# Weight splitting of one expert moved from the scan to the expert tiles

## The diff under test

The weights of the experts 0 to 2 instead of 0 to 3 are split in the scan, four pieces a chunk instead of five, at the steps 3, 10, 17 and 24 of a chunk's 32 instead of 3, 9, 15, 21 and 27. Before, the chunks 1 to 6 had five pieces each and chunk 7 had two; now the chunks 1 to 6 have four each. The late pieces go from 32 to 40, still four a tile from tile 2 on; the tiles from which the experts may run at the earliest (STARTS) go from 0, 0, 0, 0, 7, 9, 11, 13 to 0, 0, 0, 7, 9, 11, 13, 15.

```diff
-        FIRST_LATE = 4
+        FIRST_LATE = 3
         LATE_PER_STEP, LATE_STEP = 4, 2
         E_TILES, E_CHUNK = 8, 4
         STARTS = [0] * FIRST_LATE + [PIECES // LATE_PER_STEP * k + LATE_STEP + 5 for k in range(EXPERTS - FIRST_LATE)]
...
-        PER_CHUNK = 5
+        PER_CHUNK = 4
 
         def piece_slot(k):
 
-            return 3 + 6 * k
+            return 3 + 7 * k
```

## The computation

```python
h = level_emb[levels] * 0.15                    # 32 x 128 tokens, 256 wide
h = h + attn(layernorm(h))                      # selective scan, 16 states
h = h + ffn(layernorm(h))

def ffn(x):                                     # 8 experts, 2 a token
    N = 4096; C = int(1.25 * N / E * K)         # 1280
    top_v, top_i = top_k(softmax(x @ router_w.T), 2)
    for k in range(2):
        pos = running count of the tokens that chose this expert as choice k
        keep = pos < C                          # later ones are dropped
        ...
        h = gelu(einsum('ech,ehf->ecf', expert_in, w1))
        y = einsum('ecf,efh->ech', h, w2)
        out = out + y[slot] * gate * keep
```

## The kernel as it stood

| | |
|---|---|
| measured, median of three | 920.84 us |
| profiled execution | 919.34 us, span 917.6 us |
| busy over the span | TensorE 702.3, VectorE 589.1, GpSimd 498.2, ScalarE 472.0 us |
| stretch 341 to 388 us, scan (47 us) | VectorE 39.05, GpSimd 38.64, TensorE 36.42, ScalarE 23.40 us |
| stretch 597 to 907 us, tiles (310 us) | TensorE 302.88, ScalarE 175.88, VectorE 124.28 us |
| chain that ended last | TensorE 59%, VectorE 21%, ScalarE 8%, issue 8% |

### Profiler output for the unedited kernel

How to read it: one execution, slowest core, us unless ns; L and a number is a source line. 1 busy time by engine, 2 the same in 40 slices (tenths; PEclk the granted TensorE clock), 3 DMA queues, 4 the chain that set the end, 5 groups by cost and what they waited for, 6 DMA issues and landing times.

```text
span 917.6 us, 17820 instructions
## 1 busy us (share of the span) xinstructions
PE 702.3 (77%) x5348; PEld 453.6 (49%) x5349; DVE 589.1 (64%) x1148; ACT 472.0 (51%) x791; POOL 498.2 (54%) x426
## 2 busy tenths in 40 slices
PE   3143668785876768676785778799999999999992
PEld 1011123231322324123241556688888888888882
DVE  5998789878697886978879273665543333333330
ACT  3243346645546554565634827367755555555550
POOL 3377678855978879688796406342222333222222
PEclk9995569686877868778777898989999999999997
DMA  6999801201121121211201223355533333332222
GB/s 209 279 269 272 216 12 33 60 12 47 41 68 50 36 68 56 64 43 34 65 24 43 66 70 79 86 149 141 152 61 48 48 49 52 48 51 47 47 23 23
DMA packets 63984, 74.30 MB, mean 81 GB/s; under 512 B 5895, under 2 KB 57646, under 8 KB 63664
## 3 DMA queue, kind: packets, MB, share of 16 engines
q1 hardware_dynamic: 51632, 57.90, 22.8%
q0 software_dynamic: 12288, 15.58, 10.2%
HBM read 31.44 MB, written 43.52 MB: 82 GB/s over the span
## 4 chain that ended last, share of the span: by engine, by line
PE 59%; DVE 21%; ACT 8%; issue 8%; DMA 1%; SPq 1%; POOL 0%; POOLq 0%; ACTq 0%; DVEq 0%
PE bank L1792 6%; PE ybank L1711 6%; PE bank L1794 6%; PE bank L1793 6%; DVE weights L1224 5%; PE pre L1724 4%; PE pre L1817 3%; PE pre L1818 3%; PE pre L1816 3%; PE ybank L1816 3%; PE ybank L1817 3%; PE ybank L1818 3%; PE bank L1653 2%; ACT arena L866 2%; PE bank L1692 2%
## 5 line engine op out<-in xcount | busy, mean ns | idle before, releaser
L764 POOL DMA_INDIRECT out<-arena x64 | 102.8, 1606 | 227.5 <-DVE arena L1523 205.7
L742 POOL TENSOR_TENSOR weights<-weights,arena 128x512 f32<-128x512 f32 x128 | 181.9, 1422 | 44.3 <-DVE weights L1230 28.7
L1792 PE MATMUL bank<-arena,weights 128*128 128x256 f16 x512 | 142.4, 278 | 15.4 <-issue 7.3
L937 ACT ACTIVATE arena<-bank 128x512 f32<-128x512 f32 x128 | 76.4, 597 | 133.5 <-PE bank L1794 129.2
L1504 DVE SCALAR_TENSOR_TENSOR arena<-arena 128x512 f16<-128x512 f32 x128 | 87.5, 691 | 85.7 <-ACT arena L941 85.5
L1793 PE MATMUL bank<-arena,weights 128*128 128x256 f16 x512 | 141.9, 277 | 0.0
L1794 PE MATMUL bank<-arena,weights 128*128 128x256 f16 x512 | 141.5, 276 | 0.0
L866 ACT ACTIVATE arena<-bank 128x504 f32<-128x504 f32 x100 | 59.3, 593 | 106.4 <-PE bank L1653 103.5
L1224 DVE TENSOR_TENSOR_SCAN weights<-arena,bank 128x512 f32<-128x512 f32 x58 | 70.2, 1210 | 57.2 <-issue 32.5
L1653 PE MATMUL bank<-arena 64*128 64x256 f16 x256 | 59.9, 322 | 54.6 <-ACT arena L866 15.7
L718 POOL TENSOR_TENSOR weights<-weights,arena 128x504 f32<-128x504 f32 x55 | 71.7, 1304 | 53.1 <-DVE weights L1224 51.3
(11 more groups left out here) (284 smaller groups left out, 1595.9 us busy)
## 6 DMA issues: line engine op xcount, KB each, us to landing
dispatch_rows<-weights SPq DMA_DIRECT2D x18, 1192.5 KB, 18.2
arena<-in_w SPq DMA_DIRECT2D x64, 256.0 KB, 4.0
arena<-dispatch_rows SPq DMA_DIRECT2D x33, 265.0 KB, 2.9
out<-rows SPq DMA_DIRECT2D x8, 512.0 KB, 3.2
weights<-in_a_log SPq DMA_DIRECT2D x1, 2048.0 KB, 11.2
weights<-level_scratch SPq DMA_DIRECT2D x1, 1024.0 KB, 5.9
out<-arena POOLq DMA_INDIRECT x64, 3.8
weights<-in_w_inT SPq DMA_DIRECT2D x2, 256.0 KB, 3.1
```

What stands on the lines that cost most here:

```text
L742: g.tensor_tensor(pair, pair, c_sb[c % 2].unsqueeze(1).to_broadcast([P, 2, PAIRS]), ALU.mult).then_inc(odd_p, 1)
L764: g.indirect_dma_start(out=out, out_offset=bass.IndirectOffsetOnAxis(tok_i[s][:, k:k + 1], 0), in_=y_sb[s][:, k, :], in_offset=None, compu ...
L1792: mm(o, wh, x_T[s][:, 0, c, :], start=(c == 0), stop=False)
```

## Timing with the edit

The kernel now needs 1.2% more time.

The kernel after takes 930.12 us (median of six; 929.46 to 931.13) against 919.02 us for the kernel before (median of six, the three of the table above among them): a ratio of 1.0119, interval 1.0102 to 1.0136, so slower by about 11 us.

The account below looks back on a forecast made before the run. VectorE was taken as the fullest engine in the scan, TensorE as the bound in the tiles. Some 5.5 us less in the scan, nothing for late pieces and no tile lost were put at 915.5 us, range 910 to 938.

Parts of the forecast that it names:

- how many tiles the list would lose: Early tiles: three listed experts instead of four may lose real tiles, each returning at the end for 10.94 us.
- the likeliest single case: Whole kernel: the early list loses no tile and the scan's saving stays, 915.5 us.
- the other side: Early tiles: expert 3 supplied two of eight; two more tiles, 21.9 us, against 5.5 saved, end at 937 us.
- slower: Whole kernel: slower by over 0.5%, chance 0.44; within 0.5% had 0.18, faster by over 0.5% 0.38.
- 5.5 us saved in the scan: Scan on VectorE: eight pieces fewer at about 0.7 us each save some 5.5 us, bounds 3 to 8.
- The added late pieces: Tiles after the scan: eight more pieces fall where VectorE and ScalarE idle and TensorE bounds, costing nothing.
- the upper price of a piece: Scan on VectorE: the full 1.007 us a piece costs; 0.38 us from the chain was the lower price.

## Looking back

### Why the prediction was wrong

**The main cause: one tile more.** The change took expert 3 out of the list of early tiles along with its weight pieces. The eight early places are filled only with full tiles of the listed experts; with three listed one place ran as padding, and the real tile that had stood there came back at the end. The kernel ran 33 tiles instead of 32 (66 scatter-adds against 64), a tile takes 10.94 us, and 919.02 + 10.94 = 929.96 us against 930.12 measured. Two runs show it: with the list of three experts alone and the old split, 932.29 us and 33 tiles; with the new split and the list of four experts, 922.18 us and 32 tiles, the same as the kernel before within the noise (ratio 1.0017, 0.9991 to 1.0043).

**The step that failed first: how many tiles the list would lose.** The prediction named this danger and the price of a tile rightly, took no tile lost as the likeliest single case at 915.5 us, and put the other side at two tiles and 937 us. It was one: a term that stood at nothing measured 10.94 us. The choice had no row behind it, as the prediction said itself: the profile gives the number of tiles and not the rows of each expert. The measured 930.12 us lay inside the stated range of 910 to 938 us, which had been made wide enough for two tiles, but on the other side of the likeliest case, though "slower" had the largest chance of the three, 0.44. (The sum of that case, 920.84 less 5.5, gives 915.3.)

**The step that failed second: 5.5 us saved in the scan.** It was 0.7 us for each of eight pieces taken from VectorE there, and nothing was saved: the gate product that closes the last chunk's scan on VectorE stood at 490.99 us before and 491.18 after. One tile with the saving would have made 924.5 us (919.02 + 10.94 - 5.5).

The price of a piece came out right only in stretches where TensorE had its higher clock. Between the gate products of neighbouring chunks, in stretches with a mean granted clock of 0.78 to 0.82 (1 is 2.4 GHz, 0.5 is 1.2 GHz), a chunk took 55.8 us with five pieces, 54.9 to 55.9 with four, 52.1 to 52.5 with none: 0.70 us a piece. In stretches at 0.71 to 0.76 it took 56.6 to 58.4 us, whether there were five pieces or none. Before the change four stretches had 0.76, 0.79, 0.76 and 0.82; after it 0.71, 0.71, 0.82 and 0.73. With 24 of the 32 pieces left out of the scan, the kernel took 910.43 us against 919.22 beside it, some 0.37 us a piece over both clocks. After the change, what VectorE gave, TensorE took in the stretches at 0.71 to 0.73: 44.4 us instead of 42.6 or less for the same 249 instructions.

A chunk was longer at the lower clock with no piece moved, too, as the run that changed the early list alone shows. The same chunk in the kernel before and, second, in that run, with the same five pieces (stretch, length, TensorE, weight loads, VectorE, ScalarE, GpSimd, granted clock):

```profile
378.03:433.82 55.79, 40.35 (x249) 16.01 (x249) 46.51 (x92) 30.59 (x53) 45.40 (x38) 0.82 0.17 54
379.30:437.69 58.39, 46.17 (x249) 17.73 (x249) 46.30 (x91) 30.73 (x53) 45.46 (x38) 0.71 0.16 51
```

Where before and after part can be read near the gate product, where TensorE waits for VectorE's scan. TensorE's timeline of the kernel before (start us, us, line; in brackets how long it had waited and for whom):

```profile
263.64 0.19 PE L1758 MATMUL bank<-hot,ones 128*128 128x64 bf16 x1
268.11 0.39 PE L1692 MATMUL misc<-arena 96*128 96x256 f16 x1 [4.28 <-DVE weights L1224]
```

The same place in TensorE's timeline of the kernel after:

```profile
261.86 0.19 PE L1758 MATMUL bank<-hot,ones 128*128 128x64 bf16 x1
267.54 0.39 PE L1692 MATMUL misc<-arena 96*128 96x256 f16 x1 [5.49 <-DVE weights L1224]
```

After the change TensorE was through 1.78 us earlier and VectorE's scan came only 0.57 us earlier, so TensorE waited 5.49 instead of 4.28 us. TensorE's sums of states (L1711) that follow, in the timeline of the kernel before:

```profile
270.25 1.93 PE L1711 MATMUL ybank<-weights,sel 128*32 128x512 f32 x8
284.36 1.06 PE L1711 MATMUL ybank<-weights,sel 128*32 128x512 f32 x8
```

And in that of the kernel after:

```profile
269.68 1.93 PE L1711 MATMUL ybank<-weights,sel 128*32 128x512 f32 x8
284.20 1.93 PE L1711 MATMUL ybank<-weights,sel 128*32 128x512 f32 x8
```

Busy time and granted clock (the number behind GpSimd's) in steps of 3 us, two of the kernel before and the same two of the kernel after:

```profile
273.00:276.00 3.00, 2.03 (x14) 0.65 (x13) 2.94 (x10) 1.76 (x4) 2.74 (x2) 0.88 0.27 86
285.00:288.00 3.00, 2.68 (x24) 1.00 (x24) 3.00 (x4) 3.00 (x7) 2.83 (x3) 1.00 0.00 0
```

```profile
273.00:276.00 3.00, 2.23 (x11) 0.66 (x9) 2.90 (x13) 2.13 (x4) 2.16 (x2) 0.50 0.12 40
285.00:288.00 3.00, 3.00 (x20) 0.90 (x12) 2.61 (x3) 1.68 (x4) 2.86 (x3) 0.54 0.02 3
```

Both kernels came out of the wait at 1.2 GHz (0.50 from 267 to 270 us in both). Before, the clock was up for a while near 275 us and again when the sums at 284 us began, and these took 1.06 us for eight; after, it stayed at 1.2 GHz until past 287 us, and the same eight took 1.93. The lead of 0.57 us at 268 us was down to 0.16 when these sums began, and was lost in them. The Trainium skill, page "TensorE: Matmul & The Clock Gate", section "Part 1: The HAM clock gate", says that the clock is set by how busy TensorE has lately been; by that rule the trace agrees, since the clock is low behind each of these waits. Why it came back later after the change isn't shown: the clock fell at both waits, the shorter and the longer, and no run changed the wait alone.

Whether the lower clock swallows the gain, or the pieces lie off the path at any clock, was tested by keeping TensorE busy. With a product repeated in the last six steps of each chunk, the clock stayed at 0.77 and more in all stretches, and the eight pieces were then worth 4.9 us (936.02 us with 32 pieces, 931.08 us with 24), near the 5.5 us forecast. So under that load, at least, the pieces are on the path. The repeats themselves cost more than they bring back (9 to 17 us), they change TensorE's load along with its clock, and the clock was not the same in the two (0.77 to 0.80 against 0.79 to 0.84). Nor does the mean clock of a whole execution, idle time included, order the times: the 24 pieces with repeats took 933.1 us at 0.88 and 930.3 to 931.1 at 0.86, the kernel before 917.6 us at 0.835 and 922.6 at 0.856. So the stretches support the clock as the cause of the lost gain, and the runs don't isolate it.

**What held.** The added late pieces, which are split during the tiles instead of in the scan, cost nothing: the tiles after the change stand within 0.3 us of the old ones (TensorE's turn of a tile's rows at 604.82 us before stands at 605.13, that at 889.52 at 889.57). That has a limit. With 48 late pieces instead of 40, TensorE waited 4.27 us for a late piece in the profiled execution; a lead of 6.2 us at one turn of rows was 0.6 us at the next, and the median of that kernel was 920.76 us, no better than before.

### What to carry to other kernels

A constant that says when something is prepared may also say who may be scheduled: look up every use of it, and count the units of the bounding stage before and after, because one more (here 10.94 us) outweighs what the change was to save (5.5 us). Where an input decides the count, get the count itself before forecasting; the number of tiles in a profile doesn't say how many of them an expert fills. And when work is taken off one engine, look at the next engine's wait and granted clock in the same stretch, before and after: the time can come back there.

### What the runs showed of the hardware

An instruction's time can hold a wait for another engine. VectorE's split of one weight piece took from 0.66 to 1.75 us for one shape. VectorE's timeline of the kernel before (start us, us, engine, line):

```profile
292.30 1.75 DVE L1246 SCALAR_TENSOR_TENSOR weights<-arena,weights 128x512 f16<-128x512 f32 x1
```

GpSimd's timeline of the kernel before at that time:

```profile
291.96 1.54 POOL L742 TENSOR_TENSOR weights<-weights,arena 128x512 f32<-128x512 f32 x1
```

GpSimd's product ended at 293.50 us, and VectorE's split at 294.05, 0.55 us later, close to the 0.66 us that it takes at its shortest. It is no single case: of the 32 splits in the scan of the kernel before, 20 took 0.87 to 1.75 us, and each of these began while a product of GpSimd ran and ended 0.54 to 0.56 us after it; the other 12 took 0.66 to 0.69 us. Five of these 12 began within 0.02 us of the start of such a product; there it was GpSimd's product that took long, 1.82 to 1.83 us against a median of 1.27. The Trainium skill, page "SBUF — State Buffer", section "SBUF: two separate sides", says that the two engines share a pair of ports under an exclusive lock; these rows agree with it, though no run here took GpSimd's work away. The mean of 1.007 us that the forecast used as the upper price of a piece held such waits; the 0.70 us that a piece was worth at the higher clock is near its shortest time. After the change, with fewer pieces at other steps, the mean of the variance instruction (128x4) rose from 612 to 1236 ns, and that of the pieces left fell to 717 ns. So a long mean is not what is saved when the instruction goes.

TensorE's clock alternated from chunk to chunk with the same 249 TensorE instructions: with only eight pieces in the scan, chunks without a piece took 52.13, 56.83 and 52.49 us at clocks of 0.81, 0.73 and 0.81. What sets this rhythm is not shown.
